# Copying the turned adjacency to 8 bits on ScalarE alone from the second pair of row blocks on

**Trace summary.** One profiled execution on the slowest core, in us unless ns is written; L12 is line 12 of the kernel. 1 busy time (PEld: TensorE's weight loads), 2 busy tenths in 40 slices (PEclk: granted clock), 3 DMA queues, 4 the chain that ended last, 5 costly groups with the idle time before them and its releaser, 6 DMA issues. The chain is left out here.

```text
span 966.3 us, 14286 instructions
## 1 busy us (share of the span) xinstructions
PE 907.3 (94%) x5588; PEld 566.0 (59%) x5588; DVE 567.3 (59%) x1422; ACT 405.9 (42%) x621; POOL 118.2 (12%) x245
## 2 busy tenths in 40 slices
PE   2999879989799999999999999999999999999995
PEld 1878768778644455545554555468555555585553
DVE  5544555445697756777676676866623243452556
ACT  2322122222479777786786877954200000010000
POOL 0000010001010010223012220212300000000112
PEclk9999999999999999999999999999999999999999
DMA  9756333544100000001010000000000000000012
GB/s 303 312 188 258 144 143 142 228 198 141 23 22 7 11 1 12 1 1 12 1 12 0 1 6 1 1 4 2 1 0 1 1 1 1 1 1 1 23 44 76
DMA packets 21069, 56.15 MB, mean 58 GB/s; under 512 B 7693, under 2 KB 16523, under 8 KB 17931
## 3 DMA queue, kind: packets, MB, share of 16 engines
q1 hardware_dynamic: 21002, 55.24, 16.7%
HBM read 51.81 MB, written 3.42 MB: 57 GB/s over the span
## 5 line engine op out<-in xcount | busy, mean ns | idle before, releaser
L688 PE MATMUL sum<-adj_t,xs 128*128 128x256 fp8e4 (+1 forms) x1688 | 251.6, 296 | 2.7 <-DVE adj_t L1012 2.7
L783 PE MATMUL sum<-zone,xs 128*128 128x512 f16 (+1 forms) x1092 | 232.0, 364 | 0.0
L688 PEld LDWEIGHTS sum<-adj_t,xs 128*128 128x128 f16 x1688 | 160.8, 99 | 49.6 <-DVE adj_t L1012 2.9
L783 PEld LDWEIGHTS sum<-zone,xs 128*128 128x128 f16 x1092 | 106.7, 98 | 112.4
L1148 DVE TENSOR_TENSOR zone<-zone 128x1024 f16<-128x1024 f32 (+1 forms) x91 | 104.2, 1145 | 97.3 <-ACT zone L463 97.3
L766 PE MATMUL sum<-adj_t,xs 128*128 128x512 fp8e4 (+1 forms) x728 | 159.8, 365 | 0.0
L463 ACT ACTIVATE zone<-zone 128x1024 f16<-128x1024 f32 (+1 forms) x91 | 90.1, 990 | 93.3 <-PE sum L783 84.7
L439 ACT ACTIVATE adj_t<-quad 128x512 fp8e4<-128x512 bf16 x84 | 50.1, 597 | 172.0 <-PE quad L677 172.0
L1138 DVE SCALAR_TENSOR_TENSOR zone<-zone,columns,adj_t 128x512 f32<-128x512 f32 (+1 forms) x182 | 120.8, 705 | 0.1
L766 PEld LDWEIGHTS sum<-adj_t,xs 128*128 128x128 f16 x728 | 71.5, 98 | 74.8 <-issue 1.1
L426 ACT ACTIVATE zone<-slb,columns 128x512 f32<-128x512 f32 (+1 forms) x182 | 114.6, 677 | 0.2
(11 more groups left out here) (145 smaller groups left out, 778.5 us busy)
## 6 DMA issues: line engine op xcount, KB each, us to landing
zone<-in_adj_dram SPq DMA_DIRECT2D x23, 1663.5 KB, 9.0
out_dram<-x SPq DMA_DIRECT2D x6, 512.0 KB, 2.9
x<-in_x_dram SPq DMA_DIRECT2D x2, 1280.0 KB, 7.8
zone<-in_adj_dram SPq DMA_DIRECT2D x2, 832.0 KB, 8.6
zone<-in_adj_dram SPq DMA_DIRECT2D x2, 831.5 KB, 11.9
slb<-sl_rows SPq DMA_DIRECT2D x6, 256.0 KB, 3.9
zone<-in_adj_dram SPq DMA_DIRECT2D x1, 1455.6 KB, 12.1
x<-in_x_dram SPq DMA_DIRECT2D x1, 640.0 KB, 10.6
```

The lines of the kernel that those rows point to most:

```text
L688: ins = mm(bank[:, f, 0:width], parts[:, 2 * q + mi, part, f * P:(f + 1) * P], adj_t[:, 2 * q + mi, start:start + width], start=(is_first ...
L783: ins = mm(PA[:, f, 0:width], xs[:, 2 * q + mi, part, f * P:(f + 1) * P], wr[:, g % WRS, wpart, mi, 0:width], start=(q == 0 and mi == 0 an ...
```

**Timings so far.**

| | before |
|---|---|
| time of the profiled execution | 968.45 us |
| its span | 966.3 us |
| TensorE matmuls busy | 907.3 us (94%) |
| VectorE busy | 567.3 us (59%) |
| ScalarE busy | 405.9 us (42%) |
| copies to 8 bits by VectorE (L1012) | 85 of 684 ns, 58.2 us |
| copies to 8 bits by ScalarE (L439) | 84 of 597 ns, 50.1 us |

**Task.**

```python
x = _layernorm(x + L0(x, adj))   # adj @ (x @ W), 8 heads side by side, + b
x = _layernorm(x + L1(x, adj))   # attention over neighbours, gated, plus a plain adj @ (x @ W)
x = _layernorm(x + L2(x, adj))   # (adj != 0) @ (x @ W + b) / deg
x = _layernorm(x + L3(x, adj))   # (adj + I) scaled by degrees on both sides, @ mlp(x)
# in L1:
scores = s_left[:, None] + s_right[None, :]
e = jnp.where(adj_a != 0, jnp.exp(-jax.nn.leaky_relu(scores, 0.01)), 0.0)
attn = e / (jnp.sum(e, axis=1, keepdims=True) + 1e-05)
return jax.nn.sigmoid(attn_a * (attn @ h) + attn_b * (adj_b @ (x @ W_gcnb) + b_gcnb))
```

**Patch.** From pair 1 on, `keep` is called on ScalarE for every step and on VectorE for none; in pair 0 they still take turns. In the last pair ScalarE's exponentials move from steps 5 and 7 to 3 and 6, its high half from step 10 to 9, and its four high halves of the features from steps 8 to 11 to steps 8 and 11 and behind the last step. TensorE waits for VectorE's preparations (28 of them) ahead of the first centring sum, which uses the same bank of PSUM.

```diff
@@ ScalarE, layer0 @@
                 for k in range(0, Q * HALVES):
                     h, q = divmod(k, Q)
-                    if k % 2 == 1:
+                    if h > 0 or k % 2 == 1:
                         keep(k)
...
-                        if q == 5:
+                        if q == 3:
                             exponentials(0)
-                        if q == 7:
+                        if q == 6:
                             exponentials(1)
-                        if q == 10:
+                        if q == 9:
                             high(0)
-                        if 8 <= q < 12:
-                            next_high(q - 8)
+                        if q in (8, 11):
+                            next_high(q // 3 - 2)
+                for q in range(2, 4):
+                    next_high(q)
@@ TensorE, center_sums @@
                 pe.wait_ge(late_loaded, 16 * 9)
                 if k == 0:
+                    pe.wait_ge(prep_dve, 28)
                     for i in range(2):
@@ VectorE @@
             for k in range(0, Q * HALVES):
                 h, q = divmod(k, Q)
-                if k % 2 == 0:
+                if h == 0 and k % 2 == 0:
                     keep(k)
```

**Forecast.** TensorE was taken to set the first layer's pace, waiting for copies in VectorE's queue. Gains of 21.3 (waits) + 2.5 (clock) + 1 (last pair) = about 25 us gave 944.5 us, range 938 to 953.

**Effect.** Run time went down by 3.3%.

The kernel after the change took 938.47 us (median of 4, 937.54 to 940.29), the kernel before 969.88 us beside it (median of 4): a ratio of 0.9666, 95% interval 0.9646 to 0.9686. It is faster by 31.4 us; 24.4 us were forecast. The span of the profiled execution went from 966.3 to 935.4 us.

The account below looks back on a forecast made before the run.

Parts of the forecast that it names:

- ScalarE alone would keep up: First layer: one 597 ns copy a step and one 0.6 us take of sums a pair fit ScalarE's 1.1 us steps.
- The rival: First layer: turning and copying do not overlap, some 1.35 us a step, adding 39 us, about 984 us; slower had chance 0.03.
- the size of the holes: First layer, pairs between first and last: they lose 21.3 us of waits; pair 10 without its 2.22 us hole takes about 16.35.
- the lowered clock: TensorE in the first layer: fewer holes spare an estimated 2 to 3 us of lowered clock.
- a hole of about 3 us: Last pair: ScalarE holds its later copies until VectorE has masked the first weights, about 3 us replacing the 2.67 us hole.
- 1 to 2 us of waiting ahead of it: Last pair: TensorE may wait 1 to 2 us for the left row and the last row block.
- The net gain there: Last pair: net gain of 0 to 3 us, entered in the sum as 1.

**Why the prediction was right in kind and low in size.**

The main cause is what was forecast: in the first layer TensorE waited for copies that stood in VectorE's queue behind the residual of the pair before, and the change took them out of it. With only the residual moved in pairs 1 to 11 (its passes later and spread between the copies), all of VectorE's copies left with it there, and the last pair as in the change, the kernel took 941.94 us against 938.47 us for the change and 969.87 us for the kernel before; so it was the order in the queue, and not VectorE's load or its slower copy, that cost 22.4 of the 26.9 us won in these pairs. For most of the other 4.5 us, order and load were not told apart. The last 4.4 us of the change were won in the last pair: with that pair alone put back the kernel took 943.04 us.

The Trainium skill, "PSUM — Partial Sum Buffer", Engine vs sequencer instructions, says that the queues of ScalarE, VectorE and GpSimd are strictly first in, first out. The trace agrees: in pair 10 of the kernel before, VectorE sat 4.11 us waiting for products, the last 2.6 of them with tiles ready whose copy stood further back in its queue.

Point by point:

- That ScalarE alone would keep up was right. Its copy took 596 ns, a step 1.1 us, and after the change it still waited 98.6 us for TensorE. The rival, that turning and copying would run one after the other, did not come.
- The step that failed is the size of the holes. The forecast took the idle time shown ahead of a turn as all that a hole costs: two successive products started 18.57 us apart with 2.22 us idle between, so "without it a pair takes about 16.35 us". The pair took 15.99 us without it, so the hole had cost 18.57 - 15.99 = 2.58 us. The idle time of TensorE is counted from the modelled end of a pipelined matmul. With no wait, the next turn starts ahead of that end: 0.87 us after the start of a sum that is shown as 1.04 us long (206.77 to 207.64 us after the change). And in the kernel before a second, smaller wait followed the hole, two turns on: a turn started 1.05 us after its sum did (219.69 to 220.74 us), 0.18 us late, and the waits of the matmuls show no time for it. 2.22 + 0.17 + 0.18 is 2.57.
- Over the stretch of these pairs, matmuls and weight loads of the kernel before show the same waits differently:

```profile
PE quad L677 <- DVE adj_t L1012: 21.2, 14, 2.2
```

```profile
PEld quad L677 <- DVE adj_t L1012: 25.6, 21, 2.5
```

  Neither view is exact. In pair 10 the weight loads show two waits, together 2.79 us, where 2.58 us were lost:

```profile
218.36 0.23 PEld L677 LDWEIGHTS quad<-idb,zone 128*128 128x128 bf16 x4 [2.50 <-DVE adj_t L1012]
...
220.74 0.23 PEld L677 LDWEIGHTS quad<-idb,zone 128*128 128x128 bf16 x4 [0.29 <-DVE adj_t L1012]
```

  What was lost is read from the distances of the products, pair by pair. The stretch became 26.86 us shorter although the new wait for the last row block cost 17.66 - 15.99 = 1.67 us in it, so 28.5 us were removed. In nine of the eleven pairs the granted clock was 1.00 before the change too; they lost 18.6 us where the matmuls show 15.3, each 0.18 to 0.52 us more than is shown. The other two ran in part at the lower clock (windows of the kernel before):

```profile
95.33:117.45 22.12, 18.88 (x174) 16.43 (x173) 10.98 (x27) 4.67 (x8) 1.82 (x5) 0.92 0.40 155
136.92:158.43 21.51, 18.87 (x171) 15.92 (x169) 11.28 (x35) 4.67 (x8) 1.28 (x4) 0.92 0.38 150
```

  They took 16.88 and 16.85 us after the change, so they lost 9.9 us where 5.9 are shown. If their holes hid as much as those of the nine pairs (some 0.4 us a pair), the lowered clock cost about 3.3 us, an estimate; 2 to 3 us had been forecast for it. The 28.5 us are then 21.2 that are shown, some 4 that the idle times hide, and some 3.3 of lowered clock.
- The last pair: a hole of about 3 us was expected in place of the old one, and 1 to 2 us of waiting ahead of it. Measured were 2.51 us, where ScalarE holds its copies until VectorE has masked the first weights, and 1.52 us for the last row block, whose load landed just ahead of the turn. No wait of TensorE for the left row shows. The net gain there was 4.45 - 1.67 = 2.8 us, at the upper end of the 0 to 3 us forecast; the sum had taken 1. The granted clock of this stretch rose from 0.85 to 1.00 with it, and fell to 0.85 again with the old order put back. That the new order keeps the full clock isn't sure: in the run with only four steps' copies moved, whose last pair is that of the change, it was 0.91.
- So the forecast sum of 25 us lacked about 4 us in the size of holes, about 2 us in the last pair and about 1 us of lowered clock, and 31 came. The measured 938.47 us lies at the very bottom of the forecast range, and the gain of 31.4 us is beyond the 30.9 us that the range allowed at most, counted from the 968.94 us on record for the kernel before (968.94 - 938).

**What to carry to other kernels.**

Read an engine that others wait for by what stands ahead of the awaited instruction in its queue, not by its busy share: VectorE was 59% busy and made TensorE wait 28 us. Before work is moved to another engine, look whether the instructions that wait ahead of it can be put later and spread between the awaited ones; here that alone gave 22.4 of 26.9 us, though which of the two did more was not tried. Size a hole of a pipelined engine by the distance between two like instructions with and without it (18.57 and 15.99 us), since the idle time shown (2.22 us) starts at a modelled end and leaves out part.

**What the runs showed that was not expected.**

- The same hole did not always lower TensorE's clock. Of the six holes of 2.22 us in the kernel before, three (at 100.54, 142.13 and 254.41 us) were followed by steps at a lowered clock, and three (at 64.50, 181.80 and 218.36 us) by none. In the 5 us from each of the first three the granted clock was 0.66 on average, part at 1.2 and part at 2.4 GHz, and 1.00 from each of the others. The window just after the one at 142.13:

```profile
142.00:147.00 5.00, 4.87 (x31) 3.73 (x32) 1.41 (x4) 0.60 (x1) 0.93 (x3) 0.66 0.02 5
```

  Nor is it the code alone that decides. A hole of 2.5 us ahead of the last turn of the last pair left the clock at 1.00 after the change; with the same last pair and four steps' copies moved, that stretch ran at 0.91:

```profile
234.73:253.46 18.73, 16.21 (x118) 11.90 (x117) 14.02 (x39) 11.62 (x20) 1.49 (x5) 0.91 0.15 15
```

- The faster first layer runs into a load. In all five traces the last part of the last row block landed 16.3 to 18.2 us after it was asked for. In the kernel before that was still in time; in the four faster ones, whose pairs take 15.99 us at best, it landed just ahead of the turn that needs it, and TensorE had been idle 0.65 to 2.34 us. The trace names the load as the releaser in one of the four (0.65 us) and none in the others, so there it is read from the landing times.

- Pair 0, which no kernel here changes, took 3.3 us longer in one profiled run than in another: its first products started at 45.17 us with four steps' copies moved, and at 41.89 us after the change.
